# The edge loop of a graph layer: its batches written out, and another order of the steps within a batch

## The chip, the cores and the metric

The kernel runs on one core of a Trainium2 chip. What is measured is the device time of one execution in microseconds (us); the shown figures are the median of several executions, and one further execution was taken with the hardware profiler.
## The reference

3125 nodes with 256 features, 50,000 edges sorted by destination, 8 heads. Cut to what matters here:

```python
Qh, Kh, Vh = heads(x @ Wq + bq), heads(x @ Wk + bk), heads(x @ Wv + bv)
s = einsum('nhc,nhc->nh', Qh, Kh) / sqrt(HEAD_DIM)
alpha = leaky_relu(s[src] + s[dst], 0.2)          # one score for each edge and head (and for a self loop)
m = segment_max(alpha, dst); e = exp(alpha - m[dst])
a = e / segment_sum(e, dst)[dst]
attn = segment_sum(Vh[src] * a, dst) @ Wo + bo
h = batch_norm(x + attn); h = batch_norm(h + relu(h @ W1 + b1) @ W2 + b2)
x = x + h                                          # x went in layer-normalized
x = x + top2_of_6_experts(layernorm(x))
```

## The kernel before

The work runs in phases, one after the other: planning and the node projections (to about 120 us), the edge loop (`run_steps`, to about 705 us), merging with the self loops, the dense layers, routing, and the experts (to the end). Only `run_steps` is touched.

The edges stand in tiles of 128, each split where its destinations cross a window of 128 nodes; that gives 416 steps, and 16 steps make a batch, so there are 26 batches. A step gathers the rows of 128 source nodes (values and scores, 264 floats a row) from DRAM, weights them with the exponents of their scores, and sums them by destination with a product: a one-hot matrix (edge by destination) times the weighted rows, 128x272, into one of three PSUM banks (`psHome`); DVE then adds the bank to the window's accumulator (`add_home`, L762). Steps are grouped by four (`g` 0 to 3).

While batch b is summed, batch x = b + 1 is prepared, and the one-hots of b + 2 are made. On the engines:

- POOL issues one indirect gather per step, all 416 written out (L605), into a ring of three batches of rows; from batch 3 on it waits, every four steps, until the sums of batch b - 3 have been taken (`home_done`).
- ACT makes one-hots (`make_hot`: four absolute differences, L649, and one relu, L652), copies them to float for the sums (`home_hot`, L684, a ring of two groups), evacuates their transposes from PSUM (`copy_hot`, L670), copies the source scores out of the gathered rows (`copy_scores`, L660, which waits for all four groups of gathers), evacuates their transpose (`copy_scores_T`, L664), and takes the exponents (`exponent`, L674 to L677).
- PE does the sums (`sum_steps`, L978), transposes one-hots (`transpose_hot`, L934) and scores (`transpose_scores`, L927), looks up destination scores with the transposed one-hots (`look_up`, L944), and some small products that join the maxima of neighbouring steps (`step_ends`, `step_outer`, `transpose_back`, `spread_change`).
- DVE rescales the first window (`rescale`, L858 and L859), adds the sums to the windows (`add_home`), weights the rows (`messages`, L841), and between these finds the running maximum of each destination by scans and the arguments of the exponents (`local_maxima`, `join_steps`, `run_maxima`, `dst_scores`, `edge_scores`, `leaky_scores`, `exponents`, `changes`).

The order on each engine is written by hand in a function `batch(b, k, r)`. A window's number is a runtime value, so PE and DVE load four of them into registers for each group (`windows`, L594). `in_rounds` writes out batches 0 to 2, runs batches 3 to 23 as a hardware loop of seven rounds of three batches, and writes out 24 and 25. POOL does not use it. `Chain` (`link`, `mark`, `join`) counts a semaphore for DVE's instructions that depend on the one before.

Of the kernel before, what the change touches and what calls it, by code (L numbers as in the profile page):

```python
# [35 lines left out]
BATCHES = -(-(ET + NT - 1) // SB)  # L36
# [10 lines left out]
RING = 3  # L47
# [436 lines left out]
def run_steps(nc, a, io, keep, plan, home, wts, vself):  # L484
# [79 lines left out]
    rescaled = a.sem("rescaled")  # L564
# [12 lines left out]
    def more(b, n):  # L577

        return not isinstance(b, int) or b + n < BATCHES

    def in_rounds(eng, body):

        for b in range(RING):
            body(b, b % RING, b // RING)
        with eng.Fori(1, BATCHES // RING) as i:
            for k in range(RING):
                body(i * RING + k, k, i)
        for b in range(BATCHES // RING * RING, BATCHES):
            body(b, b % RING, b // RING)  # L590

    def windows(engine, b, g):
# [49 lines left out]
    def _(act):  # L642
# [11 lines left out]
        def copy_scores(x, k, r):  # L654

            for g in range(NG):
                act.wait_ge(gathered[k][g], r * (16 * G) + 16 * G)
            if past(x):
                act.wait_ge(arg_ready, x)
            nc.scalar.copy(ss[:], rows[k][:, :, D:ROW]).then_inc(ss_ready, 1)  # L660
# [5 lines left out]
        def copy_hot(x, g):  # L666
            act.wait_ge(hotT_done, x * NG + g + 1)
            if past(x) or g >= 2:
                act.wait_ge(sd_done, x * NG + g - 1)
            nc.scalar.copy(hotT[:, g % 2, :, :], psHot[g % 2][:]).then_inc(hotT_ready, 1)  # L670
# [8 lines left out]
        def home_hot(b, k, g):  # L679

            if past(b) or g >= 2:
                act.wait_ge(home_done, b * SB + g * G - G)
            act.wait_ge(hot_ready, b * NG + g + 1)
            nc.scalar.copy(hotHome[:, g % 2, :, :], hot16[:, k, g, :, :]).then_inc(home_hot_ready, 1)  # L684

        def batch(b, k, r):
            x, kx = b + 1, (k + 1) % RING
            home_hot(b, k, 1)
            if more(b, 1):
                copy_hot(x, 0)  # L690
                copy_hot(x, 1)
            home_hot(b, k, 2)
            if more(b, 1):
                copy_scores(x, kx, r + (k + 1) // RING)
                copy_scores_T(x)
            if more(b, 2):
                make_hot(b + 2, (k + 2) % RING, 0)
            if more(b, 1):
                copy_hot(x, 2)
                copy_hot(x, 3)  # L700
            home_hot(b, k, 3)
            if more(b, 2):
                make_hot(b + 2, (k + 2) % RING, 1)
            if more(b, 1):
                exponent(x, kx)
                home_hot(x, kx, 0)
            if more(b, 2):
                make_hot(b + 2, (k + 2) % RING, 2)
                make_hot(b + 2, (k + 2) % RING, 3)
        run_edges(act)  # L710
        for g in range(NG):
# [16 lines left out]
    def _(dve):  # L728
# [11 lines left out]
        for g, members in enumerate(groups):  # L740
            k, n = g % 2, len(members)
# [119 lines left out]
        def batch(b, k, r):  # L861

            x, kx = b + 1, (k + 1) % RING
            w = windows(mybir.EngineType.DVE, b, 0)
            rescale(b, w[0])
            add_home(b, k, 0, w[0])
            messages(b, k, 1)
            add_home(b, k, 1, w[1])
            add_home(b, k, 2, w[2])
            add_home(b, k, 3, w[3])  # L870
            if more(b, 1):
                local_maxima(x)

            w = windows(mybir.EngineType.DVE, b, 1)
            add_home(b, k, 4, w[0])
            messages(b, k, 2)
            add_home(b, k, 5, w[1])
            if more(b, 1):
                join_steps(x, kx)
            add_home(b, k, 6, w[2])  # L880
            w2 = windows(mybir.EngineType.DVE, b, 2)
            add_home(b, k, 7, w[3])
            if more(b, 1):
                run_maxima(x)

            add_home(b, k, 8, w2[0])
            messages(b, k, 3)
            add_home(b, k, 9, w2[1])
            if more(b, 1):
                dst_scores(x)  # L890
            add_home(b, k, 10, w2[2])
            if more(b, 1):
                edge_scores(x)
            add_home(b, k, 11, w2[3])
            if more(b, 1):
                leaky_scores(x, kx)

            w = windows(mybir.EngineType.DVE, b, 3)
            add_home(b, k, 12, w[0])
            if more(b, 1):  # L900
                exponents(x)
            add_home(b, k, 13, w[1])
            if more(b, 1):
                changes(x)
                messages(x, kx, 0)
            add_home(b, k, 14, w[2])
            add_home(b, k, 15, w[3])

        local_maxima(0)
        join_steps(0, 0)  # L910
# [11 lines left out]
    def _(pe):  # L922
        def transpose_scores(x):
            pe.wait_ge(ss_ready, x + 1)
            if past(x):
                pe.wait_ge(arg_ready, x)
            nc.tensor.transpose(psS, ss[:].rearrange("p s h -> p (s h)"), ident[:]).then_inc(ssT_done, 1)  # L927

        def transpose_hot(x, k, g):
# [4 lines left out]
                last = nc.tensor.transpose(psHot[g % 2][:, s, :], hot16[:, k, g, s, :], ident16[:])  # L934
            last.then_inc(hotT_done, 1)

        def look_up(x, g):

            w = windows(mybir.EngineType.PE, x, g)
            pe.wait_ge(hotT_ready, x * NG + g + 1)  # L940
            if g == 0 and past(x):
                pe.wait_ge(sd_ready, x)
            for s in range(g * G, g * G + G):
                last = nc.tensor.matmul(psD[:, s, :], hotT[:, g % 2, s % G, :],  # L944
                                        sParts[:, bass.ds(w[s % G], 1), :, :].rearrange("p a t h -> p (a t h)"), start=True, stop=True)
            last.then_inc(sd_done, 1)
# [34 lines left out]
        def batch(b, k, r):  # L981
            x, kx = b + 1, (k + 1) % RING
            if not more(b, 1):
                for g in range(NG):
                    sum_steps(b, k, g * G, g * G + G)
                return
            sum_steps(b, k, 0, 2)
            transpose_hot(x, kx, 0)
            transpose_hot(x, kx, 1)
            sum_steps(b, k, 2, 4)  # L990
            transpose_scores(x)
            look_up(x, 0)
            sum_steps(b, k, 4, 6)
            step_ends(x)
            look_up(x, 1)
            sum_steps(b, k, 6, 8)
            step_outer(x)
            transpose_hot(x, kx, 2)
            transpose_hot(x, kx, 3)
            sum_steps(b, k, 8, 9)  # L1000
            look_up(x, 2)
            look_up(x, 3)
            sum_steps(b, k, 9, 10)
            transpose_back(x)
            sum_steps(b, k, 10, 12)
            sum_steps(b, k, 12, 16)
            spread_change(x)
# [10 lines left out]
        pe.wait_ge(dT_copied, len(groups))  # L1018
        transpose_hot(0, 0, 0)
        transpose_hot(0, 0, 1)  # L1020
        look_up(0, 0)
        transpose_hot(0, 0, 2)
        look_up(0, 1)
        transpose_hot(0, 0, 3)
        look_up(0, 2)
        look_up(0, 3)
        transpose_scores(0)
        step_ends(0)
        step_outer(0)
# [889 lines left out]
```

## Time and profile before

| | us |
|---|---|
| median of 3 runs | 1159.56 |
| lowest, highest run | 1158.76, 1160.41 |
| the profiled execution, its own time | 1160.51 |
| its span, first to last instruction | 1158.7 |
| edge loop, first gather to last add | 119.1 to 705.4 |

Busy over the whole span: PE 873.5 us (75%), DVE 716.6 (62%), POOL 558.9 (48%), ACT 492.4 (42%). Times of the trace are microseconds from the start of the span, durations of single instructions often nanoseconds (ns). In the views below, a bracket such as [1.23 <-DMA ...] is the time for which the engine stood idle ahead of the instruction and what ended it; "issue" means that the profile shows nothing it waited for. The granted clock (PEclk) is the share of TensorE's full speed that was granted in a stretch.

### The profile page before, as it was taken

What the parts mean: (1) busy time and instruction counts of PE and PEld (TensorE: products, weight loads), DVE (VectorE), ACT (ScalarE), POOL (GpSimd) and SP (SyncE); (2) the same over time, 40 slices, a digit from 0 to 9 for tenths busy, and PEclk for the clock granted to TensorE, in tenths of its full rate; (3) what the DMA queues carried; (4) which work ended last, traced back from release to release, by engine and by line L of the source; (5) the groups of instructions that cost most, each with busy time, mean ns of one, the idle gap of its engine ahead of it and who ended that gap; (6) DMA issues with size and microseconds to landing.
All of it is one profiled execution on the core that took longest, in us unless ns stands there. A gap on an engine that the chain in (4) does not pass through costs nothing. (4 is left out here: it accounts for less than half of the span.)

```text
span 1158.7 us, 16727 instructions
## 1 busy us (share of the span) xinstructions
PE 873.5 (75%) x3636; PEld 578.0 (50%) x3637; DVE 716.6 (62%) x1900; ACT 492.4 (42%) x1198; POOL 558.9 (48%) x591
## 2 busy tenths in 40 slices
PE   4699367886877877887877873989967249999950
PEld 2365244554554544554554542434455138888850
DVE  7666368787787777787777788831265742222216
ACT  0233766556566556556556531121133114444420
POOL 2011677777777777767677403100000027777730
PEclk9899568678787778778688687989978559999985
DMA  5011853334433333333333200090012012322338
GB/s 165 14 50 48 220 147 108 109 109 110 109 107 109 109 108 105 101 98 107 96 102 102 71 0 1 0 302 1 0 36 73 5 36 87 94 93 96 92 115 267
DMA packets 66872, 107.24 MB, mean 93 GB/s; under 512 B 16473, under 2 KB 49262, under 8 KB 66798
## 3 DMA queue, kind: packets, MB, share of 16 engines
q0 software_dynamic: 25728, 71.99, 22.1%
q1 hardware_dynamic: 41070, 34.50, 9.4%
q14 instruction: 56, 0.46, 0.1%
q8 instruction: 18, 0.29, 0.1%
HBM read 88.73 MB, written 17.72 MB: 92 GB/s over the span
## 5 line engine op out<-in xcount | busy, mean ns | idle before, releaser
L605 POOL DMA_INDIRECT steps_rows<-node_table,plan_step_srcI x416 | 397.2, 955 | 148.8 <-issue 125.2
L978 PE MATMUL steps_psHome<-steps_rows,steps_hotHome 128*128 128x272 f32 x832 | 332.9, 533 | 35.0 <-DVE edges_home L762 21.2
L978 PEld LDWEIGHTS steps_psHome<-steps_rows,steps_hotHome 128*128 128x128 f32 x832 | 185.4, 251 | 100.7 <-DVE edges_home L762 46.9
L762 DVE TENSOR_TENSOR edges_home<-edges_home,steps_psHome 128x272 f32 x416 | 180.7, 434 | 68.4 <-PE steps_psHome L978 42.0
L649 ACT ACTIVATE steps_away<-plan_iota,plan_negRel 128x128 bf16<-128x128 f32 x416 | 132.3, 390 | 0.0
L841 DVE TENSOR_TENSOR steps_rows<-steps_rows,steps_psExp 128x1024 f32<-128x1024 f32 x104 | 126.3, 1214 | 1.6 <-ACT steps_rows L677 1.3
L1711 POOL DMA_INDIRECT experts_xg<-x_rows,dense_gatherI x60 | 67.5, 1126 | 109.0 <-POOLq L1890 91.0
L670 ACT COPY steps_hotT<-steps_psHot 128x512 bf16<-128x512 bf16 x104 | 55.7, 585 | 106.9 <-PE steps_psHot L934 106.9
L1718 POOL DMA_INDIRECT expert_rows<-experts_zo,dense_scatterI x60 | 59.5, 992 | 36.5 <-DVE experts_zo L1772 26.6
L684 ACT CAST steps_hotHome<-steps_hot 128x512 f32<-128x512 bf16 x104 | 63.8, 615 | 18.5 <-PE steps_psHome L978 18.5
L251 PE MATMUL project_psQKV<-nodes_wqkv,project_xnT_ring 128*128 128x512 f32 (+1 forms) x200 | 70.3, 496 | 0.0
L652 ACT ACTIVATE steps_hot<-steps_away 128x512 bf16<-128x512 bf16 x104 | 65.5, 630 | 3.3
L1772 DVE TENSOR_TENSOR experts_zo<-experts_psE,dense_eb 128x256 f32<-128x256 f32 x60 | 25.3, 425 | 66.9 <-PE experts_psE L1828 66.9
L944 PE MATMUL steps_psD<-steps_s_parts,steps_hotT 128*128 x416 | 51.1, 190 | 20.3 <-issue 15.7
L1764 DVE COPY experts_wbuf<-dense_ew 128x1028 f32 x30 | 20.9, 700 | 67.5 <-ACT experts_h L1745 66.8
L944 PEld LDWEIGHTS steps_psD<-steps_s_parts,steps_hotT 128*128 128x128 bf16 x416 | 36.8, 104 | 48.1 <-issue 38.0
L1817 PE MATMUL experts_psA<-experts_xgT,experts_wbuf 128*128 128x256 f32 x240 | 58.6, 388 | 0.8 <-ACT experts_xgT L1736 0.8
L1745 ACT ACTIVATE experts_h<-experts_psB,experts_wbuf 128x256 f32<-128x256 f32 x60 | 28.4, 473 | 70.8 <-PE experts_psB L1817 70.8
L1828 PE MATMUL experts_psE<-dense_ew,experts_h 128*128 x240 | 57.1, 381 | 0.7 <-ACT experts_h L1745 0.7
L1817 PE MATMUL experts_psB<-experts_h,experts_wbuf 128*128 128x256 f32 x240 | 56.8, 379 | 0.0
L165 POOL COPY all_xnT<-project_xnT_ring 128x256 f32 (+1 forms) x25 | 10.0, 400 | 91.2 <-ACT project_xnT_ring L185 91.2
L1257 PE MATMUL ffn_psF<-all_xnT,all_w 128*128 (+2 forms) x112 | 47.1, 576 | 5.5 <-DVE all_xnT L1285 5.5
(303 smaller groups left out, 1266.7 us busy)
## 6 DMA issues: line engine op xcount, KB each, us to landing
steps_rows<-node_table,plan_step_srcI POOLq DMA_INDIRECT x416, 2.8
experts_z<-expert_rows SPq DMA_DIRECT2D x12, 512.0 KB, 8.7
node_table<-project_qkv SPq DMA_DIRECT2D x25, 132.0 KB, 1.7
edges_x_rows<-node_table SPq DMA_DIRECT2D x1, 3200.0 KB
edges_x_rows<-in_x_dram SPq DMA_DIRECT2D x1, 3072.0 KB
dense_xN<-in_x_dram SPq DMA_DIRECT2D x1, 3072.0 KB
dense_ew<-in_L_ffn_expert_w_dram SPq DMA_DIRECT2D x4, 768.0 KB
x_rows<-route_x SPq DMA_DIRECT2D x6, 512.0 KB, 2.9
```

What stands on the lines that cost most here:

```text
L251: last = nc.tensor.matmul(psQKV[k][:, lo:hi], xnT_ring[:, k, c * P:(c + 1) * P], wqkv[:, c, lo:hi], start=(c == 0), stop=(c == DC - 1))
L605: pool.indirect_dma_start(rows[b % RING][:, s, 0:ROW], None, io["table"], bass.IndirectOffsetOnAxis(plan["srcI"][:, b * SB + s:b * SB + s ...
L649: last = nc.scalar.activation(away[:, g % 2, s, :], plan["iota"][:], ACT.Abs, bias=plan["negRel"][:, bass.ds(x * SB + g * G + s, 1)])
L652: nc.scalar.activation(hot16[:, k, g, :, :], away[:, g % 2, :, :], ACT.Relu, bias=1.0, scale=-1.0).then_inc(hot_ready, 1)
L684: nc.scalar.copy(hotHome[:, g % 2, :, :], hot16[:, k, g, :, :]).then_inc(home_hot_ready, 1)
L762: nc.vector.tensor_tensor(h, h, psHome[(k * SB + s) % BANKS][:, 0:HOME], ALU.add).then_inc(home_added, 1)
L841: nc.vector.tensor_tensor(v, v, ex, ALU.mult).then_inc(msg_ready, 1)
L944: last = nc.tensor.matmul(psD[:, s, :], hotT[:, g % 2, s % G, :], sParts[:, bass.ds(w[s % G], 1), :, :].rearrange("p a t h -> p (a t h)"), ...
L978: nc.tensor.matmul(psHome[(k * SB + s) % BANKS][:, 0:HOME], hotHome[:, s // G % 2, s % G, :], rows[k][:, s, :], start=True, stop=True).the ...
L1711: pool.indirect_dma_start(xg[:, i % GRING, b, :], None, io["x2"], bass.IndirectOffsetOnAxis(gatherI[:, col:col + 1], 0)).then_inc(gathered ...
L1718: pool.indirect_dma_start(io["mixed"], bass.IndirectOffsetOnAxis(scatterI[:, col:col + 1], 0), zo[:, i % 2, b, :], None).then_inc(zo_out[i ...
L1817: last = nc.tensor.matmul(ps[o][:, 0:S], wbuf[:, i % 2, lo:lo + P], src[:, i % 2, c, :], start=(c == 0), stop=(c == DC - 1))
```

## The change

`in_rounds` writes out all 26 batches for ACT, DVE and PE. In ACT's batch the score copy goes to the head, its transpose's evacuation behind two copies of one-hots, two of the makings of one-hots go forward by one place each, and the first home one-hot of the next batch goes in front of the exponents. In DVE's batch the parts of the preparation are spread anew among the adds, and the windows are loaded one or two adds ahead. PE's score transpose goes in front of the sums of steps 2 and 3 and waits for `rescaled` too; its window numbers are loaded two groups at a time. What is computed stays.

```diff
     def in_rounds(eng, body):
-        for b in range(RING):
-            body(b, b % RING, b // RING)
-        with eng.Fori(1, BATCHES // RING) as i:
-            for k in range(RING):
-                body(i * RING + k, k, i)
-        for b in range(BATCHES // RING * RING, BATCHES):
+        for b in range(BATCHES):
             body(b, b % RING, b // RING)
...
             home_hot(b, k, 1)
             if more(b, 1):
+                copy_scores(x, kx, r + (k + 1) // RING)
                 copy_hot(x, 0)
                 copy_hot(x, 1)
+                copy_scores_T(x)
             home_hot(b, k, 2)
-            if more(b, 1):
-                copy_scores(x, kx, r + (k + 1) // RING)
-                copy_scores_T(x)
             if more(b, 2):
                 make_hot(b + 2, (k + 2) % RING, 0)
+                make_hot(b + 2, (k + 2) % RING, 1)
             if more(b, 1):
                 copy_hot(x, 2)
                 copy_hot(x, 3)
             home_hot(b, k, 3)
             if more(b, 2):
-                make_hot(b + 2, (k + 2) % RING, 1)
+                make_hot(b + 2, (k + 2) % RING, 2)
             if more(b, 1):
+                home_hot(x, kx, 0)
                 exponent(x, kx)
-                home_hot(x, kx, 0)
             if more(b, 2):
-                make_hot(b + 2, (k + 2) % RING, 2)
                 make_hot(b + 2, (k + 2) % RING, 3)
...
-            w = windows(mybir.EngineType.DVE, b, 0)
-            rescale(b, w[0])
-            add_home(b, k, 0, w[0])
+            w0 = windows(mybir.EngineType.DVE, b, 0)
+            rescale(b, w0[0])
+            add_home(b, k, 0, w0[0])
             messages(b, k, 1)
-            add_home(b, k, 1, w[1])
-            add_home(b, k, 2, w[2])
-            add_home(b, k, 3, w[3])
+            add_home(b, k, 1, w0[1])
+            add_home(b, k, 2, w0[2])
             if more(b, 1):
                 local_maxima(x)
-
-            w = windows(mybir.EngineType.DVE, b, 1)
-            add_home(b, k, 4, w[0])
+            w1 = windows(mybir.EngineType.DVE, b, 1)
+            add_home(b, k, 3, w0[3])
             messages(b, k, 2)
-            add_home(b, k, 5, w[1])
+            add_home(b, k, 4, w1[0])
             if more(b, 1):
                 join_steps(x, kx)
-            add_home(b, k, 6, w[2])
-            w2 = windows(mybir.EngineType.DVE, b, 2)
-            add_home(b, k, 7, w[3])
+            add_home(b, k, 5, w1[1])
+            add_home(b, k, 6, w1[2])
             if more(b, 1):
                 run_maxima(x)
-
+            w2 = windows(mybir.EngineType.DVE, b, 2)
+            add_home(b, k, 7, w1[3])
+            messages(b, k, 3)
             add_home(b, k, 8, w2[0])
-            messages(b, k, 3)
+            if more(b, 1):
+                dst_scores(x)
             add_home(b, k, 9, w2[1])
             if more(b, 1):
-                dst_scores(x)
+                edge_scores(x)
             add_home(b, k, 10, w2[2])
             if more(b, 1):
-                edge_scores(x)
+                leaky_scores(x, kx)
+            w3 = windows(mybir.EngineType.DVE, b, 3)
             add_home(b, k, 11, w2[3])
             if more(b, 1):
-                leaky_scores(x, kx)
-
-            w = windows(mybir.EngineType.DVE, b, 3)
-            add_home(b, k, 12, w[0])
-            if more(b, 1):
                 exponents(x)
-            add_home(b, k, 13, w[1])
+            add_home(b, k, 12, w3[0])
             if more(b, 1):
                 changes(x)
+            add_home(b, k, 13, w3[1])
+            if more(b, 1):
                 messages(x, kx, 0)
-            add_home(b, k, 14, w[2])
-            add_home(b, k, 15, w[3])
+            add_home(b, k, 14, w3[2])
+            add_home(b, k, 15, w3[3])
...
         def transpose_scores(x):
             pe.wait_ge(ss_ready, x + 1)
             if past(x):
                 pe.wait_ge(arg_ready, x)
+                pe.wait_ge(rescaled, x * 2)
...
             sum_steps(b, k, 0, 2)
             transpose_hot(x, kx, 0)
             transpose_hot(x, kx, 1)
+            transpose_scores(x)
+            w0, w1 = (windows(mybir.EngineType.PE, x, g) for g in (0, 1))
             sum_steps(b, k, 2, 4)
-            transpose_scores(x)
-            look_up(x, 0)
+            look_up(x, 0, w0)
             sum_steps(b, k, 4, 6)
             step_ends(x)
-            look_up(x, 1)
+            look_up(x, 1, w1)
+            w2, w3 = (windows(mybir.EngineType.PE, x, g) for g in (2, 3))
             sum_steps(b, k, 6, 8)
             step_outer(x)
             transpose_hot(x, kx, 2)
             transpose_hot(x, kx, 3)
             sum_steps(b, k, 8, 9)
-            look_up(x, 2)
-            look_up(x, 3)
+            look_up(x, 2, w2)
+            look_up(x, 3, w3)
```

Left out are the new parameter of `look_up`, which takes the loaded numbers in place of loading them, and the calls ahead of the loop, which load them in place.

## Rows read from the trace of the kernel before

**Rows 1.** Stretches: length; busy us (count) of PE, PEld, DVE, ACT, POOL; PEclk, DMA, GB/s

```profile
198.71:220.23 21.52, 18.02 (x81) 12.11 (x79) 16.55 (x45) 12.77 (x35) 16.34 (x18) 0.68 0.39 108
177.79:262.46 84.67, 68.55 (x298) 44.54 (x296) 66.14 (x181) 50.36 (x134) 64.26 (x68) 0.74 0.40 110
177.79:672.18 494.39, 389.94 (x1707) 251.40 (x1705) 379.55 (x1036) 290.16 (x762) 352.52 (x370) 0.77 0.37 102
691.85:705.41 13.56, 9.11 (x29) 4.00 (x28) 10.63 (x21) 1.24 (x2) 0.00 (x0) 1.00 0.01 2
```

**Rows 2.** Waits of DVE, 177.7 to 692 us: total us, times, longest

```profile
DVE edges_home L762 <- PE steps_psHome L978: 37.1, 83, 0.8
DVE edges_home L858 <- issue: 21.1, 6, 3.9
DVE edges_home L762 <- DVE edges_home L762: 20.3, 93, 0.3
DVE steps_fwd L768 <- ACT steps_ssT L664: 16.6, 18, 1.1
```

**Rows 3.** DVE in order of time at a branch: start, us, instruction, [idle before]

```profile
350.63 0.42 DVE L858 SCALAR_TENSOR_TENSOR edges_home<-steps_psJoin,edges_home 128x256 f32 x1 [3.45 <-issue]
```

**Rows 4.** Line 586, the loop itself: DVE's branch (durations in ns, first and last start)

```profile
L586 DVEq COMPARE_BRANCH  x7: 50/63/72, 282.6 to 671.5; - x7
```

**Rows 5.** Line 605, all gathers: durations in ns, first and last start us

```profile
L605 POOL DMA_INDIRECT steps_rows<-node_table,plan_step_srcI x416: 941/946/1214, 119.1 to 655.0; - x139
```

**Rows 6.** POOL in order of time: first gather, batch 1's last, batch 15's first

```profile
119.09 1.13 POOL L605 DMA_INDIRECT steps_rows<-node_table,plan_step_srcI  x1 [9.10 <-issue]
...
158.37 0.95 POOL L605 DMA_INDIRECT steps_rows<-node_table,plan_step_srcI  x1 [0.30 <-issue]
...
421.08 0.95 POOL L605 DMA_INDIRECT steps_rows<-node_table,plan_step_srcI  x1 [0.31 <-issue]
```

**Rows 7.** ACT in order of time: three score copies, and one to the next

```profile
161.31 0.30 ACT L660 COPY steps_ss<-steps_rows 128x128 f32<-128x128 f32 x1 [1.23 <-DMA steps_rows<-node_table,plan_step_srcI]
...
202.54 0.30 ACT L660 COPY steps_ss<-steps_rows 128x128 f32<-128x128 f32 x1
203.27 0.27 ACT L664 COPY steps_ssT<-steps_psJoin 128x128 f32<-128x128 f32 x1 [0.42 <-PE steps_psJoin L927]
...
209.94 1.07 ACT L670 COPY steps_hotT<-steps_psHot 128x512 bf16<-128x512 bf16 x2 [4.57 <-PE steps_psHot L934]
...
216.99 0.21 ACT L674 ACTIVATE steps_ratio<-steps_was_arg 1x8 f32<-1x8 f32 x1 [3.63 <-DVE steps_was_arg L832]
...
217.61 0.60 ACT L684 CAST steps_hotHome<-steps_hot 128x512 f32<-128x512 bf16 x1
218.12 1.27 ACT L649 ACTIVATE steps_away<-plan_iota,plan_negRel 128x128 bf16<-128x128 f32 x4
...
219.96 1.26 ACT L649 ACTIVATE steps_away<-plan_iota,plan_negRel 128x128 bf16<-128x128 f32 x4
...
221.79 0.60 ACT L684 CAST steps_hotHome<-steps_hot 128x512 f32<-128x512 bf16 x1
222.30 1.06 ACT L670 COPY steps_hotT<-steps_psHot 128x512 bf16<-128x512 bf16 x2
223.25 0.63 ACT L684 CAST steps_hotHome<-steps_hot 128x512 f32<-128x512 bf16 x1
223.77 0.30 ACT L660 COPY steps_ss<-steps_rows 128x128 f32<-128x128 f32 x1
...
675.64 0.31 ACT L660 COPY steps_ss<-steps_rows 128x128 f32<-128x128 f32 x1
```

**Rows 8.** The page's costliest groups: the adds (busy, mean ns, idle before)

```profile
L762 DVE TENSOR_TENSOR edges_home<-edges_home,steps_psHome 128x272 f32 x416 | 180.7, 434 | 68.4 <-PE steps_psHome L978 42.0
```

**Rows 9.** Line 594, PE's register loads of window numbers: durations in ns

```profile
L594 PEldq TENSOR_LOAD <-plan_windowI x104: 328/333/527, 137.6 to 683.2; - x104
```

**Rows 10.** DVE in order of time: the rescale of the last batch

```profile
691.85 0.42 DVE L858 SCALAR_TENSOR_TENSOR edges_home<-steps_psJoin,edges_home 128x256 f32 x1 [0.21 <-DVE edges_home L762]
```

More of the change, by code:

```diff
@@ L935, in transpose_hot, with look_up @@
             last.then_inc(hotT_done, 1)
-        def look_up(x, g):
-            w = windows(mybir.EngineType.PE, x, g)
+        def look_up(x, g, w):
             pe.wait_ge(hotT_ready, x * NG + g + 1)
@@ L1020, in _ @@
         transpose_hot(0, 0, 1)
-        look_up(0, 0)
+        look_up(0, 0, windows(mybir.EngineType.PE, 0, 0))
         transpose_hot(0, 0, 2)
-        look_up(0, 1)
+        look_up(0, 1, windows(mybir.EngineType.PE, 0, 1))
         transpose_hot(0, 0, 3)
-        look_up(0, 2)
-        look_up(0, 3)
+        look_up(0, 2, windows(mybir.EngineType.PE, 0, 2))
+        look_up(0, 3, windows(mybir.EngineType.PE, 0, 3))
         transpose_scores(0)
```

## The prediction

> **What bounds the kernel now.** I read the views in this order: stretches of the edge loop, batch by batch (which engine is full?), the waits of DVE, POOL's gathers in order of time, and ACT's rows over one batch.
>
> The edge loop (26 batches of 16 steps) runs from about 119 us, the first gather, to 705.41 us, more than half of the span, so everything that the change touches lies there. A batch is counted here from one rescale (L858) to the next: batches 1 to 23 take 494.39 us, 21.50 us each [rows 1]. DVE is busy 16.5 us of such a batch and PE 17 to 18, at a granted clock of 0.68 in batch 2 and 0.77 over all [rows 1]: neither is full. What ends the period is a ring of waits. DVE waits for ACT's score transpose (16.6 us in 18 waits, about 1 us per batch), for PE's sums (37.1 us in 83 waits, about 1.45 per batch), for its own previous add (20.3 us in 93, 0.21 each), and 21.1 us in 6 waits for nothing the profile shows, ahead of L858 [rows 2]. Those six are the loop's branch, which DVE meets seven times and takes six times; the gap follows it, as at 350.63, where DVE resumes after 3.45 us [rows 3, 4].
>
> A second limit lies close under this. The gathers are issued by POOL alone, 416 of them, 941 to 1214 ns each, median 946 [rows 5], with 0.30 us between two: one every 1.25 us, 20.0 per batch [rows 6]. From 119.09 to 421.08, fifteen batches, it is never held long, and the mean is 301.99 / 15 = **20.13 us per batch** [rows 6]. The loop at 21.50 is slower than POOL, so POOL runs ahead; later it waits for its buffers, and its last gather starts at 655.0 [rows 5]. At the start the other side holds: the first score copy in the loop, at 161.31, waits for a DMA for 1.23 us; the last gather it needs ended on POOL at 158.37 + 0.95 = 159.32, so scores can be copied 2.0 us after the gather ends [rows 6, 7]. Any batch shorter than 20.13 us runs into the gathers again.
>
> **The change part by part.**
>
> Batches written out: no taken branch, so the six DVE gaps of about 3.5 us go. Some of it was given back in the next batch, as ACT and PE ran ahead meanwhile. The net is read from code that runs for the first time, without a branch: batches 1 to 4 take 84.67 / 4 = 21.17 us against 21.50 [rows 1]; 23 x 0.33 = 7.5 us. The cost of straight code is bounded by nothing (those four batches) and by one gap of 3 us for each new page of instructions; I take nothing, as batches 1 to 4 were new code on all three engines and DVE shows its six unexplained gaps only at the branch.
>
> ACT's order: today, between the exponents at 216.99 and the next score copy at 223.77, 6.78 us, ACT runs a home one-hot (217.61 to 218.12, 0.51), two makings of one-hots (1.84 and 1.83), home one-hot 1 (0.51), two copies of transposed one-hots (0.95) and home one-hot 2 (0.52) [rows 7]. After the change only the exponents, one making and home one-hot 1 stand there. 0.51 + 1.84 + 0.95 + 0.52 = 3.82 us less. What is moved goes into two holes: ACT idles 4.57 us ahead of the copies at 209.94 and 3.63 us ahead of the exponents at 216.99 [rows 7]. One making more (1.84) goes into the first; the second trades one making for another and takes the home one-hot, 0.51 of 3.63. So both cost nothing; if the second hole closes, the exponents and `messages(x, 0)`, for which DVE waits, come late by up to 0.51. The home one-hot's wait for step 11's sum now stands ahead of the exponents; the hole covers that too.
>
> Two copies of one-hots now stand between the score copy and the copy of its transpose: 0.95 us added, 0.42 of which was a wait for PE [rows 7]: 0.53.
>
> PE's order: the score transpose stands ahead of the sums of steps 2 and 3, so a late score copy holds them, and with them two adds of DVE at 0.43 [rows 8]: 0.87 at most from score copy to rescale; nothing if the adds fall into DVE's waits for PE. Its new wait for `rescaled` is met early in the batch, before the gather lets the scores in. Register loads: as many as before, 0.33 us each on PE [rows 9], now two together. Covered by PE's wait for scores in one place; by its stock of queued sums in the other; if not, 0.33 each per batch, under the gather's pace anyway.
>
> DVE's order: the joins, maxima and scores come one or two adds earlier and fill some 0.21 us gaps between adds, but adds 5 and 6 now stand together; I count zero.
>
> Period of the engines by themselves: score copy to score copy is 223.77 - 202.54 = 21.23 today [rows 7]. 21.23 - 3.82 + 0.53 + 0.87 = **18.8 us**, or 17.4 without the additions. Both are under 20.13: the next late thing is the gather. So of some 2.7 us that the order and the loop would give per batch only 21.50 - 20.13 can be had, and POOL, never held by buffers, sets the pace.
>
> The sum, in the profiled execution: gathers go on at 20.13 to the end, 119.09 + 26 x 20.13 - 0.30 = 642.2; the last batch's scores are copied 2.0 later, at 644.2, against 675.64 now [rows 7]: 31.4 us earlier. From there to the rescale of batch 25 it is 691.85 - 675.64 = 16.21 now [rows 7, 10]; with 0 to 1.4 added I take 17.0, since DVE's 1.45 us of waits for PE absorb part: 0.8 lost. Batch 25 itself, 13.56 us [rows 1], keeps its work. The end moves from 705.41 to 674.8, **30.6 us**. What follows the loop is unchanged. The profiled execution is 1160.51 us, its span 1158.7; less 30.6 is 1129.9; the median of the runs shown is 0.95 lower, so **1129.0 us**.
>
> A rule that speaks against this. The row: gathers took 941 to 1214 ns while DVE was busy three quarters of the time, and 16 x 1.25 = 20.0 against 20.13 leaves 0.13 us per batch for whatever disturbs POOL [rows 1, 5, 6]. The Trainium skill (SBUF — State Buffer, "Who interferes with whom") says that a DVE instruction with two SBUF inputs contends with a GpSimd instruction that reads SBUF, and that certain copies block it outright; a fuller DVE would then slow the gathers. By the row the sum stays; by the rule it would be the last rival below.
>
> **The rivals.**
> - *The engines stay slower than the gathers*: a wait I haven't priced, such as home one-hot 1 waiting for the previous batch's last sum at a low granted clock, keeps the period between 20.13 and 21.17. At 20.6 the rescale of batch 24 falls at 177.79 + 23 x 20.6 = 651.6 instead of 672.18 [rows 1]: 1139.0. For it: the granted clock of 0.68 in batch 2; against it: 1.3 us to spare.
> - *Only the branch counts*, since the ring of waits closes elsewhere: 7.5 us less, 1152. Against it: the holes in ACT are in every batch.
> - *The change gives nothing*: straight code pays at new pages what the branch cost: 1159.6.
> - *Slower by instruction supply*: PE and ACT, which repeat the loop today with no gap like DVE's, get new code in every batch. It decides from 21.5 - 18.8 = 2.7 us of stalls on the path per batch, about one gap. With two of 3.0: 18.8 + 6.0 = 24.8, 23 x 3.3 = 76 us more, 1235. Against it: batches 1 to 4.
> - *Slower by the gathers*: if each took the longest 1.21 + 0.30 us, 24.2 per batch, 23 x 2.7 = 62 more, 1222. It decides from 21.5 / 16 = 1.34 us per gather. Against it: a median of 946 ns under today's DVE.
>
> **How the numbers follow.** Gather-paced 0.68; engines slower than gathers 0.16; branch only 0.07; nothing 0.03; slower by instructions 0.04, by gathers 0.02. The first alone spans 1126 to 1131: downwards 1.4 if the last eleven batches gather at 20.0, and 1.5 if DVE's waits for PE go after the last score copy; upwards 1.4 if the gathers lose another 0.13 per batch, and 0.6 for 17.6 instead of 17.0. Runs differ by 0.8 about their median, so 1125 below; above, the range goes into the second case up to 1142, a period of 20.7, which leaves about 2 in 10 out. Faster by over 0.2% (about what a measurement of this kernel can tell from no change): 0.68 + 0.16 + 0.07 = 0.91; within it 0.03; slower 0.06.
>
> **What would show it.** Right: gathers 1.25 us apart to the end, the last ending near 642 with no wait for PE's sums; in nearly every batch the score copy idle for the gather's DMA, 2 us after POOL's last; no DVE gap of 3 us at L858; batches of 20.1; the last add near 675. Wrong: POOL waiting for sums (engines are the bound), DVE, PE or ACT idle on "issue" for microseconds (instructions), gathers above 1.0 us in the mean (POOL slowed), or exponents waiting behind the home one-hot. I'd be wrong most simply if ACT reached the score copy later than the gathers.

## The result, and the profile after

| | before | changed |
|---|---|---|
| median, us | 1159.99 (4 runs, 1158.76 to 1160.43) | 1133.31 (4 runs, 1130.74 to 1133.95) |
| ratio, 95% interval | | 0.9768 [0.975, 0.9786] |
| profiled execution, its span | 1160.51, 1158.7 | 1130.74, 1129.0 |

The change is 26.7 us faster, 2.3%. The forecast was 1129.0 in 1125 to 1142. Lines have moved by five or six: the gathers are L600 now, the score copy L655, the adds L756, the rescale L852.

First the gathers over the whole run, then the last two in order of time. They answer to [rows 5, 6].

```profile
L600 POOL DMA_INDIRECT steps_rows<-node_table,plan_step_srcI x416: 942/946/1302, 118.8 to 641.0; - x139
...
DMA to landing us min/median/max: 2.7/2.8/3.9
```

```profile
639.74 0.95 POOL L600 DMA_INDIRECT steps_rows<-node_table,plan_step_srcI  x1 [0.30 <-issue]
640.99 0.95 POOL L600 DMA_INDIRECT steps_rows<-node_table,plan_step_srcI  x1 [0.30 <-issue]
```

The last gather starts at 641.0, not 655.0, and the median is the old 946 ns. POOL now issues at its own pace to the end. Its waits say the same (total us, times, longest): 40 waits for PE's sums are left, but none over the 0.3 us that stand between any two gathers.

```profile
POOL steps_rows L600 <- issue: 114.2, 375, 0.3
POOL steps_rows L600 <- PE steps_psHome L970: 12.2, 40, 0.3
```

Who waits for the gathers is seen in ACT's waits, 177 to 661 us:

```profile
ACT steps_ss L655 <- DMA steps_rows<-node_table,plan_step_srcI: 77.5, 24, 4.9
ACT steps_hotHome L679 <- PE steps_psHome L970: 56.7, 49, 2.7
ACT steps_ratio L669 <- DVE steps_was_arg L826: 32.0, 24, 1.6
ACT steps_hotT L665 <- PE steps_psHot L927: 16.4, 24, 4.0
```

The score copy waits for a gather's DMA in each of 24 batches, 3.2 us in the mean. Before, it did so once [rows 7]. ACT in order of time at one such place shows the new order and the wait: exponents, one making, home one-hot 1, then nothing until the scores are there.

```profile
578.03 0.29 ACT L672 ACTIVATE steps_rows<-steps_ar 128x128 f32<-128x128 f32 x1
578.23 1.26 ACT L644 ACTIVATE steps_away<-plan_iota,plan_negRel 128x128 bf16<-128x128 f32 x4
579.52 0.63 ACT L647 ACTIVATE steps_hot<-steps_away 128x512 bf16<-128x512 bf16 x1
580.06 0.60 ACT L679 CAST steps_hotHome<-steps_hot 128x512 f32<-128x512 bf16 x1
583.63 0.30 ACT L655 COPY steps_ss<-steps_rows 128x128 f32<-128x128 f32 x1 [2.97 <-DMA steps_rows<-node_table,plan_step_srcI]
583.84 1.06 ACT L665 COPY steps_hotT<-steps_psHot 128x512 bf16<-128x512 bf16 x2
584.79 0.28 ACT L659 COPY steps_ssT<-steps_psJoin 128x128 f32<-128x128 f32 x1
```

Behind ACT the others wait too. PE's sums now stand behind the score transpose, which waits for ACT's copy in each of these batches:

```profile
PE steps_psJoin L920 <- ACT steps_ss L655: 61.3, 24, 4.3
```

DVE's waits, 177 to 661 us, answer to [rows 2]: the 21.1 us ahead of the rescale and the waits for the score transpose are gone, and its waits for PE's sums are fewer and longer (36 of up to 4.4 us, in place of 83 of up to 0.8).

```profile
DVE edges_home L756 <- PE steps_psHome L970: 63.6, 36, 4.4
DVE edges_home L756 <- DVE edges_home L756: 9.7, 46, 0.2
DVE edges_home L756 <- issue: 5.7, 15, 0.5
DVE edges_home L852 <- DVE edges_home L756: 5.1, 24, 0.2
```

The stretches answer to [rows 1] (columns as there): batches 1 to 23, and the last batch.

```profile
178.79:640.72 461.93, 346.66 (x1706) 205.19 (x1703) 369.77 (x1035) 291.77 (x759) 350.09 (x368) 0.90 0.40 109
662.78:676.05 13.27, 9.20 (x29) 4.01 (x28) 10.63 (x21) 1.24 (x2) 0.00 (x0) 1.00 0.00 0
```

461.93 / 23 = 20.08 us per batch in place of 21.50. The busy time of DVE, ACT and POOL is within 3% of before; that of PE fell by 11%, at a granted clock of 0.90 in place of 0.77.

### The profile page after: what moved, and what is told of

It reads as the page before. It is cut to its first block and busy times, and to the rows that moved or that the text cites. A ratio compares the mean times of both kernels' runs of the same rounds, so it can differ in the third digit from the quotient of the medians.

```text
span 1129.0 us, 14790 instructions
## 1 busy us (share of the span) xinstructions
PE 828.1 (73%) x3636; PEld 530.9 (47%) x3636; DVE 706.4 (63%) x1899; ACT 494.7 (44%) x1198; POOL 558.7 (49%) x591
## 5 line engine op out<-in xcount | busy, mean ns | idle before, releaser
L600 POOL DMA_INDIRECT steps_rows<-node_table,plan_step_srcI x416 | 396.8, 954 | 135.5 <-issue 114.2
L970 PE MATMUL steps_psHome<-steps_rows,steps_hotHome 128*128 128x272 f32 x832 | 308.0, 481 | 64.4 <-DVE edges_home L756 33.9
L756 DVE TENSOR_TENSOR edges_home<-edges_home,steps_psHome 128x272 f32 x416 | 180.0, 433 | 96.9 <-PE steps_psHome L970 71.4
L970 PEld LDWEIGHTS steps_psHome<-steps_rows,steps_hotHome 128*128 128x128 f32 x832 | 151.7, 216 | 151.1 <-DVE edges_home L756 85.5
L1758 DVE COPY experts_wbuf<-dense_ew 128x1028 f32 x30 | 20.8, 697 | 68.5 <-ACT experts_h L1739 67.7
L920 PE MATMUL steps_psJoin<-all_ident,steps_ss 128*128 128x128 f32 x26 | 9.2, 353 | 64.8 <-ACT steps_ss L655 64.8
L1811 PEld LDWEIGHTS experts_psA<-experts_xgT,experts_wbuf 128*128 128x128 f32 x240 | 46.6, 195 | 7.7 <-issue 1.1
```

Of the source, the lines that this page charges most:

```text
L600: pool.indirect_dma_start(rows[b % RING][:, s, 0:ROW], None, io["table"], bass.IndirectOffsetOnAxis(plan["srcI"][:, b * SB + s:b * SB + s ...
L756: nc.vector.tensor_tensor(h, h, psHome[(k * SB + s) % BANKS][:, 0:HOME], ALU.add).then_inc(home_added, 1)
L970: nc.tensor.matmul(psHome[(k * SB + s) % BANKS][:, 0:HOME], hotHome[:, s // G % 2, s % G, :], rows[k][:, s, :], start=True, stop=True).the ...
L1811: last = nc.tensor.matmul(ps[o][:, 0:S], wbuf[:, i % 2, lo:lo + P], src[:, i % 2, c, :], start=(c == 0), stop=(c == DC - 1))
```

## The experiments

Two theories. **G**: in the changed kernel POOL's gathers set the pace, and the engines alone would need less. **R**: the engines' ring of waits still sets it, and merely got shorter, through one part of the change or another. A period below is always the time from rescale to rescale; where it carries a verdict, it is the mean of batches 5 to 23, nineteen of them, where the start-up is over. On that count it was 409.72 / 19 = 21.56 us before and is 382.23 / 19 = 20.12 in the changed kernel (columns as in [rows 1]):

```profile
262.46:672.18 409.72, 321.38 (x1411) 206.86 (x1410) 313.41 (x856) 239.80 (x629) 288.25 (x303) 0.78 0.37 101
258.49:640.72 382.23, 286.57 (x1410) 169.79 (x1407) 305.48 (x855) 241.03 (x627) 289.89 (x304) 0.90 0.40 109
```

### Parts of the change, with all gathers

**Only the batches written out** (orders as before):

```diff
-        for b in range(RING):
-            body(b, b % RING, b // RING)
-        with eng.Fori(1, BATCHES // RING) as i:
-            for k in range(RING):
-                body(i * RING + k, k, i)
-        for b in range(BATCHES // RING * RING, BATCHES):
+        for b in range(BATCHES):
             body(b, b % RING, b // RING)
```

> Only the batches written out, every order as before. Theory G (in the changed kernel POOL's gathers set the pace, one every 1.25 us, 20.1 us per batch, and the engines alone would need less): without the new orders the engines' ring of waits stays at about 21.2 us per batch, so some 7 to 8 us less than before, 1150 to 1154 us, and the score copy waits for no gather after the first batches. Rival R (the branch is what counted): most of the whole gain, 1133 to 1140 us. Rival I (straight code pays in instruction supply what the branch cost): 1159 us or more.

1139.8 us, ratio 0.9833 [0.9817, 0.985]. That is 19.4 us less, not 7 to 8: the upper end of what the rival gave, and for the rival's reason. The pace did not go to the gathers: ACT's waits of this run, 177 to 661 us, hold none for a DMA; it waits for PE and DVE as before, and the period is 388.89 / 19 = 20.47 us.

```profile
ACT steps_hotT L665 <- PE steps_psHot L929: 89.4, 23, 4.5
ACT steps_ratio L669 <- DVE steps_was_arg L827: 82.3, 23, 3.8
ACT steps_ssT L659 <- PE steps_psJoin L922: 10.8, 24, 0.6
```

```profile
262.33:651.22 388.89, 318.97 (x1410) 214.62 (x1407) 311.73 (x855) 237.01 (x628) 288.46 (x303) 0.75 0.40 107
```

Up to the rescale of batch 5 the two kernels are level (262.46 us before, 262.33 here); behind it this one needs 409.72 - 388.89 = 20.8 us less, and the six gaps, 21.1 us together [rows 2], all stand in that stretch. Straight code alone is worth 1.09 us per batch, and what is left to the gathers' pace is only 0.35.

POOL's waits for PE's sums are no longer than 0.3 us in this run either, and its last gather starts at 641.7 us. A POOL that runs unheld to the end therefore doesn't show that the others wait for it; the score copy's waits do.

**All new orders, but the loop kept** (the same diff, turned round, on the changed kernel):

> The new orders on all three engines, but the hardware loop kept. Theory G: in the changed kernel ACT stands idle 3.2 us per batch in front of the score copy; a branch gap of 3 us on DVE in one of three batches fits into three times 3.2 us, so the pace stays with the gathers: 1131 to 1138 us, as the changed kernel. Rival R (the branch counts by itself): six gaps of 3.0 us come back, 1145 to 1152 us.

1131.6 us, ratio 0.976 [0.9743, 0.9776]: no slower than the changed kernel. The six gaps are back in DVE's waits (177 to 665 us), all 21.7 us of them, and cost nothing. ACT's waits for the gathers (177 to 661 us) have shrunk in their place: 49.7 us instead of 77.5.

```profile
DVE edges_home L857 <- issue: 21.7, 6, 4.1
```

```profile
ACT steps_ss L660 <- DMA steps_rows<-node_table,plan_step_srcI: 49.7, 23, 3.3
```

**DVE's new order, without ACT's and without the score transpose's new place**, written out:

```diff
 # ACT: batch() as before; PE:
+            sum_steps(b, k, 2, 4)
             transpose_scores(x)
             w0, w1 = (windows(mybir.EngineType.PE, x, g) for g in (0, 1))
-            sum_steps(b, k, 2, 4)
             look_up(x, 0, w0)
```

(PE's loads of window numbers by twos and its wait for `rescaled` stay as in the changed kernel.)

> Batches written out and DVE's new order, but ACT's order and the place of PE's score transpose as before. Theory G: what made the engines faster than the gathers is ACT's order (3.8 us less between exponents and next score copy); without it the ring stays near 21 us per batch: 1147 to 1154 us. Rival: DVE's spreading does it, 1131 to 1138 us.

1131.94 us, ratio 0.9764 [0.9748, 0.978]: the rival's number. Here I was wrong. DVE's order takes only a few tenths of a microsecond per batch off the 20.47 of straight code, but that is nearly all that there was to take: the batches from 1 to 23 take (644.10 - 179.21) / 23 = 20.21 us. ACT waits for gathers hardly at all (177 to 661 us), so this kernel happens to run at the gathers' pace without being held by them.

```profile
ACT steps_ss L655 <- DMA steps_rows<-node_table,plan_step_srcI: 3.3, 6, 1.1
```

**ACT's and PE's new orders, DVE's as before**, written out (the changed kernel with DVE's `batch` of the kernel before):

> Batches written out, ACT's and PE's new orders, but DVE's order as before. Theory G: the engines alone come out 0 to 2 us per batch slower than in the changed kernel, which 3.2 us of idle time cover: 1131 to 1138 us. Rival (the spreading of DVE's work is needed to get under the gathers' pace): 1140 to 1150 us, with the score copy waiting for gathers in few batches.

1129.74 us, ratio 0.9743 [0.9727, 0.9759]; here every score copy waits:

```profile
ACT steps_ss L655 <- DMA steps_rows<-node_table,plan_step_srcI: 48.6, 24, 2.9
```

These three and the changed kernel lie between 1129.7 and 1133.3 with intervals that overlap, so none is shown to be the best. Three quite different kernels that end at the same time speak for a common floor, G; but that the floor is the gathers' has to be shown by moving them.

### Moving the gathers

**A quarter of the gathers left out**, so that POOL needs 15 us per batch:

```diff
             for s in range(SB):
+                if b >= RING and s % G == G - 1:
+                    continue
...
-                act.wait_ge(gathered[k][g], r * (16 * G) + 16 * G)
+                act.wait_ge(gathered[k][g], r * (16 * (G - 1)) + 16 * G)
```

> The changed kernel with a quarter of the gathers left out from batch 3 on (the fourth step of each group keeps the rows of three batches before, so its part of the result is that of old rows); all else runs. POOL then needs 12 x 1.25 = 15 us per batch. Theory G: the engines set their own pace, which the idle time in the changed kernel puts at 20.1 - 3.2 = 16.9 us per batch; over 22 batches 65 to 70 us less than the changed kernel, 1060 to 1072 us; by the prediction's sum of 18.8 us per batch 1102 us. Rival (the engines' ring sets 20 us): 1130 to 1136 us.

1082.34 us, ratio 0.9326 [0.9311, 0.9342]: 51 us under the changed kernel. R is out. Fewer transfers did not make the engines' own work shorter: in batches 5 to 23 DVE is busy 305.62 us (305.48 in the changed kernel), ACT 241.25 (241.03), and the granted clock is 0.91 (0.90). What went is waiting. The engines' own period is 342.85 / 19 = 18.04 us. My 16.9 was too low, the idle time of one engine is not the slack of the ring: with the gathers out of the way ACT runs into the next wait, for PE. The prediction's 17.4 to 18.8 holds it. Stretch of batches 5 to 23, and ACT's waits (199.7 to 596.3 us), with no DMA among them:

```profile
253.46:596.31 342.85, 280.31 (x1410) 173.62 (x1408) 305.62 (x855) 241.25 (x627) 208.49 (x219) 0.91 0.33 88
```

```profile
ACT steps_hotHome L681 <- PE steps_psHome L972: 47.8, 44, 1.7
ACT steps_hotT L667 <- PE steps_psHot L929: 45.6, 44, 2.5
ACT steps_ratio L671 <- DVE steps_was_arg L828: 20.8, 20, 1.5
```

**A short memset behind every gather:**

```diff
+                nc.gpsimd.memset(spare[:, b * SB + s:b * SB + s + 1], 0.0)
```

> The changed kernel with one very small memset (128 x 1) behind every gather on POOL. Theory G: whatever it adds to the pitch of the gathers comes out 416 times, some 0.1 to 0.2 us each: 40 to 85 us more, 1173 to 1216 us, and the added time equals 416 times the growth of the pitch to within 3 us. Rival (gathers are hidden under the ring): less than 10 us more.

1133.56 us, ratio 0.9772 [0.9755, 0.9788]: no time at all, where I expected 40 to 85 us more. It tells nothing between the theories, since the pitch did not grow either: POOL in order of time shows the memset inside what was 0.30 us of idle time, and the gathers still 1.25 us apart.

```profile
300.12 0.95 POOL L601 DMA_INDIRECT steps_rows<-node_table,plan_step_srcI  x1 [0.19 <-issue]
301.06 0.12 POOL L603 MEMSET steps_spare<- 128x1 f32 x1
301.37 0.95 POOL L601 DMA_INDIRECT steps_rows<-node_table,plan_step_srcI  x1 [0.19 <-issue]
```

**A long memset behind every gather** (128 x 512, each waiting for the one before it by a semaphore):

```diff
+                pool.wait_ge(spared, b * SB + s)
+                nc.gpsimd.memset(spare[:], 0.0).then_inc(spared, 1)
```

> The changed kernel with a memset of 128 x 512 behind every gather on POOL. The short memset went into the 0.30 us between two gathers and left their pitch at 1.25 us; this one is longer than that gap. Theory G (gathers set the pace): the pitch grows by 0.2 to 0.4 us and the time by 416 times that growth less nothing, 83 to 166 us, 1216 to 1300 us. Rival (the pace is the ring's, near 20 us by coincidence, and gathers have room): the pitch may grow by 0.1 us without any time.

1297.97 us, ratio 1.1196 [1.1178, 1.1215]. The pitch is 403.43 - 401.78 = 1.65 us:

```profile
401.78 0.95 POOL L602 DMA_INDIRECT steps_rows<-node_table,plan_step_srcI  x1 [0.17 <-issue]
402.73 0.54 POOL L605 MEMSET steps_spare<- 128x512 f32 x1
403.43 0.95 POOL L602 DMA_INDIRECT steps_rows<-node_table,plan_step_srcI  x1 [0.17 <-issue]
```

0.40 us more, 416 times, is 166 us; the time grew by 1297.97 - 1133.31 = 164.7. What a gather takes longer comes out in full, and as waiting for the gathers: ACT's waits, 200 to 820 us, hold 223.8 us of it in place of 77.5.

```profile
ACT steps_ss L659 <- DMA steps_rows<-node_table,plan_step_srcI: 223.8, 24, 9.7
```

With the run with fewer gathers, which shows the other direction, G stands: POOL's pitch is the pace.

### How much room the engines have

**Eight more ACT instructions per batch, then sixteen**, behind the last making of one-hots (the number is 8 or 16):

```diff
+            for _ in range(8):
+                nc.scalar.activation(spare[:, b % 2, _, :], plan["iota"][:], ACT.Abs)
```

> The changed kernel with eight more absolute differences on ACT in every batch, written to a spare tile, behind the last making of one-hots: 8 x 0.29 = 2.3 us of ACT in the stretch ahead of the score copy. Theory G: the 3.2 us for which ACT waits for the gather cover it: 1131 to 1138 us. Rival (ACT's stretch is on the path): 25 x 2.3 = 58 us more, near 1190 us.

1131.83 us, ratio 0.9751 [0.9733, 0.9768]: the added work costs nothing. It is not 8 x 0.29 = 2.3 us per batch, though, since the added instructions overlap and start 0.20 us apart: 1.6 us. Of ACT's 74.7 us of waits for gathers between 200 and 660 us, 38.8 are left:

```profile
ACT steps_ss L656 <- DMA steps_rows<-node_table,plan_step_srcI: 38.8, 23, 2.5
```

> As the kernel with eight, but sixteen: 4.7 us of ACT per batch. Theory G: 3.2 us of waiting for the gather and about 1 us of waiting for the last sum cover most of it; 0.5 to 1.5 us per batch come out, 1143 to 1171 us. If the cover were only 3.2: 1171 us. Rival (ACT on the path): 1133 + 25 x 4.7 = 1250 us.

1139.28 us, ratio 0.9818 [0.9801, 0.9834]: 6 us more than the changed kernel, under the 1143 to 1171 expected. The period of batches 5 to 23 is 389.24 / 19 = 20.49 us, and ACT's waits, 200 to 660 us, hold none for a gather: the engines' ring sets the pace again.

```profile
261.06:650.30 389.24, 305.52 (x1410) 182.58 (x1408) 306.75 (x856) 299.39 (x933) 294.47 (x305) 0.83 0.40 107
```

```profile
ACT steps_hotHome L680 <- PE steps_psHome L973: 55.8, 45, 1.9
ACT steps_ratio L670 <- DVE steps_was_arg L829: 29.4, 22, 1.5
ACT steps_hotT L666 <- PE steps_psHot L930: 18.0, 22, 0.9
```

The time stayed low because the added work was smaller than I counted, not because the cover was larger. ACT's busy time grew by (299.39 - 241.03) / 19 = 3.1 us per batch, not by 4.7. Of these 3.1 us, 0.37 came out, although ACT waited 3.2 us per batch for gathers: the room was 2.7 us, less than the idle time.

### What each part is worth to the engines alone

Three more kernels with a quarter of the gathers left out show the engines' own pace under parts of the change.

> Own pace of the engines with ACT's and PE's new orders alone: batches written out, DVE's order as before, and a quarter of the gathers left out from batch 3 on (the fourth step of each group keeps old rows), so that POOL needs 15 us per batch and sets nothing. The prediction's sum for ACT and PE (3.82 us less, 0.53 + 0.87 more) taken from the 20.44 us per batch of the kernel that is only written out gives 18.0 us, about 1085 us, beside 1082 with DVE's new order as well. Rival (DVE's new order carries a large part): 19 us per batch or more, 1107 us or more.

> Own pace with DVE's new order alone: batches written out, ACT's order and the score transpose's place as before, a quarter of the gathers left out from batch 3 on. In the run with all gathers the score copy hardly waited for them and the period was 20.2 us, so the engines set it there: 20.1 to 20.3 us per batch again, 1128 to 1133 us. Rival (it was the gathers): below 19.5 us per batch, under 1118 us.

> Own pace with all new orders but the hardware loop kept, a quarter of the gathers left out from batch 3 on. Written out, the engines need 17.9 us per batch (1082 us). If the branch gap of 3.0 us per three batches comes out in full and the loop's register instructions cost 0.2 to 0.3 us per batch: 19.1 to 19.2 us, 1108 to 1113 us. Rival (the gap is given back by the batches behind it): 18.2 us per batch, 1090 us.

Stretches of batches 5 to 23 of the three, in this order:

```profile
254.94:607.74 352.80, 278.30 (x1410) 183.42 (x1408) 307.67 (x856) 241.21 (x628) 209.45 (x219) 0.87 0.32 85
```

```profile
259.09:644.57 385.48, 314.37 (x1410) 195.89 (x1408) 309.62 (x855) 237.13 (x628) 207.96 (x218) 0.77 0.29 78
```

```profile
255.07:630.82 375.75, 292.85 (x1411) 182.44 (x1410) 306.81 (x856) 241.73 (x627) 208.07 (x219) 0.86 0.30 80
```

| written out | ACT's and PE's order | DVE's order | engines' own period, us | time, us |
|---|---|---|---|---|
| yes | before | before | 20.47 (all gathers, never held by them) | 1139.8 |
| yes | before | new | 20.29 | 1129.5 |
| yes | new | before | 18.57 | 1094.79 |
| yes | new | new | 18.04 | 1082.34 |
| no | new | new | 19.78 | 1117.44 |

Ratios, in the order of the texts: 0.9456 [0.944, 0.9472], 0.9747 [0.9731, 0.9763], 0.9648 [0.9632, 0.9664]. In the first row PE's loads and its wait for `rescaled` are those of the kernel before too; in the second they are the new ones.

ACT's and PE's orders are worth 20.47 - 18.57 = 1.90 us per batch. This holds the clock too: between the same two kernels the granted clock rises from 0.75 to 0.87, and PE's busy time falls from 318.97 / 19 = 16.8 to 278.30 / 19 = 14.6 us per batch. How much of the 1.90 comes by the order itself and how much by the clock, no run separates. DVE's order is worth 0.53 beside the others. Alone it is 0.18 by the two profiled executions, but that of the second row (1133.69 us) was the slowest of its four; the medians differ by 1139.8 - 1129.5 = 10.3 us, some 0.4 per batch. Writing out is worth 1.74 under the new orders.

Two of the three differ from what was expected by about half a microsecond per batch: the one with DVE's order as before (18.57 for 18.0 us; 1094.8 for 1085) and the one with the loop (19.78 for 19.2; 1117 for 1108 to 1113). The one with DVE's order alone came out as expected. Together the parts would take the engines from 21.56 to 18.04; the gathers let 20.12 come out.

## Why the prediction was right

**The floor.** The step that carries the forecast held to the microsecond: the last gather was put at 642.2 and ended at 640.99 + 0.95 = 641.94. The fifteen batches in which POOL ran unheld before gave the pace of all twenty-six. That it is the floor, and not a neighbour of it, is shown from both sides: fewer gathers, less time; a longer pitch, more time, one for one. Of the prediction's signs, the score copy's wait in every batch is the one that decides; a last gather that ends near 642 without a wait for sums is seen with straight code alone as well, at 1139.8 us.

**The sum.** The last score copy starts at 645.14, 0.9 later than said, since it could start only 3.2 us after POOL's last gather ended and not 2.0; from there to the rescale of batch 25 it is 662.78 - 645.14 = 17.6 us, where I took 17.0 between 16.2 and 17.6; the last batch took 13.27 in place of 13.56. (The reason given for 17.0, DVE's waits for PE, was misread a little: 37.1 us over 24 batches is 1.55 per batch, not 1.45.) The last add ends at 676.05, said 674.8, and what follows the loop kept its length (453 us). So the profiled execution came out at 1130.74, said 1129.9.

```profile
645.14 0.30 ACT L655 COPY steps_ss<-steps_rows 128x128 f32<-128x128 f32 x1 [4.90 <-DMA steps_rows<-node_table,plan_step_srcI]
```

```profile
662.78 0.43 DVE L852 SCALAR_TENSOR_TENSOR edges_home<-steps_psJoin,edges_home 128x256 f32 x1 [0.21 <-DVE edges_home L756]
...
675.61 0.44 DVE L756 TENSOR_TENSOR edges_home<-edges_home,steps_psHome 128x272 f32 x1 [0.21 <-DVE edges_home L756]
```

The rest of the 4.3 us between 1129.0 and 1133.31 is the step from the profiled execution to the median. I carried over the 0.95 us by which the profiled one was above the median before; this time it was the fastest of its four runs, 2.6 below the median. Why the other three took 2 to 3 us longer is not settled: only the profiled one has a trace. The prediction allowed 0.8 us about the median and gave the gather-paced case 1126 to 1131. The median of 1133.31 lies above that, in the part of the range that was meant for engines slower than the gathers; the mechanism was the first case's all the same.

**Writing out** was the term that was mis-sized: 7.5 us by itself in the prediction, 19.4 measured. The step that failed is the one by which part of each gap was given back in the next batch, with the net read from batches 1 to 4, 21.17 us each. Those four are still start-up: at their end the kernel with only straight code is level with the one before, as said above. By the rescales in order of time, the thirteen of batches 5 to 23 without a gap take 20.6 us in the mean in the kernel before, close to the 20.47 of straight code, and the six with one take 23.6. So of some 3.5 us per gap about 3.1 stay, and these make 19 of the 20.8 us; little is given back.

Under the new orders, with fewer gathers, the loop costs beside the gaps too: a batch without one takes 18.8 us where straight code takes 18.04, one with a gap 21.8. The trace counts 126 to 129 entries of DVE and its sequencer in a batch of the loop and 87 in a written-out one; the difference is register arithmetic for addresses and semaphore counts. That this is what costs the 0.8 us is not shown, and the granted clock was lower as well, 0.86 in place of 0.91. The forecast did not suffer, since all of it goes under the gathers' pace.

**ACT's order** was given 3.82 us less and 1.40 more, 2.4 us per batch together with PE; measured 1.90, with the clock in it. **DVE's order** was counted as zero; measured 0.2 to 0.5. The engines' own period was put at 18.8 or 17.4 and is 18.04. That this lies inside is in part luck: the sum starts from 21.23 us, where straight code alone brings 20.47, and what ACT's and PE's orders gave less than said, DVE's gave more.

**The rivals.** That the engines stay slower than the gathers would have been true of two of the five kernels of the table: of the one with only straight code, and barely of the one with DVE's order beside it. That only the branch counts was put at 1152; by itself it gave 1139.8, and the orders took the rest down to the gathers' pace. That instructions run short in straight code did not happen: in the changed kernel, 177 to 661 us, waits for "issue" are at most 0.5 us on DVE and 0.8 on PE, and ACT has none. The Trainium skill (Runtime: NRT & Kernel Launch, "Instruction fetch mechanics") gives a reason: instructions are fetched ahead in sequence, so crossing into a new page is mostly hidden, while a taken branch out of the fetched pages waits for a fetch. The trace fits that, with six gaps of up to 4.1 us on DVE where the loop is kept and none without it; in the kernel before, three transfers on an instruction queue fall between 345 and 351 us, about DVE's gap that ends at 350.63, and none between 352 and 365. But no run here separates a fetch from another cost of the branch. The slowing of the gathers by a fuller DVE, beside which the prediction named the Trainium skill (SBUF — State Buffer, "Who interferes with whom"), was not seen: DVE's busy share in batches 1 to 23 went from 379.55 / 494.39 = 77% to 369.77 / 461.93 = 80%, and the gathers' median stayed at 946 ns. The run with fewer gathers is the harder test: there DVE is busy 305.62 / 342.85 = 89% of the time, and the median is 949 ns.

## What to carry to other kernels

Before pricing an edit in a pipelined loop, look for the engine that runs ahead and is held by its buffers only late: its unheld pace is the floor, and here it gave the time to 0.1% of the profiled execution, although the term of straight code was off by a factor of 2.6. Gains that end on the same floor don't add: straight code alone gave 19.4 us, the orders alone with the loop kept 27.6, both together 26.7. To prove such a floor, make the suspected stream both lighter and heavier, and check that the added work really lengthens it: a memset that slipped into an idle gap proved nothing, and instructions that overlap add less than their durations say.

## What was not expected of the hardware

- Between two gathers POOL shows 0.30 us of idle time in which a 0.12 us memset runs for free; a 0.55 us memset lengthens the pitch from 1.25 to 1.65 us.
- The granted clock of batches 1 to 23 went from 0.77 to 0.90 with the change, and it goes with ACT's and PE's orders, not with the period. In batches 5 to 23 the four kernels with the old ones show 0.75 to 0.79 at 20.25 to 21.56 us per batch; the ten with the new ones show 0.81 to 0.91 at 18.04 to 26.5, the slowest of all, with the long memset, 0.81. PE does the same work in a different order there. Which of the two orders moves the clock was not tried.
- Where the trace tells the landing of a gather's DMA, it came 2.7 to 3.9 us after the issue, median 2.8. A late one is made up: in the changed kernel the score copy for batch 17 starts at 484.34 us, 3.0 us after POOL's last gather in place of the usual 2.0; that period is 21.59 us (rescales at 480.17 and 501.76), the next 18.74. Only the lateness of the last batch stays in the time.
